# Bias lines stored by SyncE, maxima products in 32-row groups, preparation in short pieces, and new orders in a two-layer transformer kernel

**Trace summary.** How to read it: one execution, slowest core, us unless ns; L and a number is a source line. 1 busy time by engine, 2 the same in 40 slices (tenths; PEclk the granted TensorE clock), 3 DMA queues, 4 the chain that set the end, 5 groups by cost and what they waited for, 6 DMA issues and landing times.

```text
span 137.8 us, 2170 instructions; the slowest of 8 cores (130.7 to 137.8 us)
## 1 busy us (share of the span) xinstructions
PE 109.7 (80%) x751; PEld 69.1 (50%) x751; DVE 82.1 (60%) x203; ACT 66.0 (48%) x147; POOL 44.1 (32%) x65
## 2 busy tenths in 40 slices
PE   6758969570498976999793899889697976999990
PEld 1328726230484665454341345554443845887880
DVE  0329056250006797789999978887804785357782
ACT  3000497464708999777540000255676012599800
POOL 8512600000000010108999631500083030278530
PEclk9999999998569999999999779999999997799999
DMA  3999407999910000000002960004403000000004
GB/s 101 190 298 296 148 0 119 362 296 178 276 59 2 5 0 0 0 0 0 0 0 47 219 120 0 0 5 60 21 0 76 5 0 0 0 0 0 5 0 152
DMA packets 9070, 10.47 MB, mean 76 GB/s; under 512 B 6428, under 2 KB 7364, under 8 KB 8676
## 3 DMA queue, kind: packets, MB, share of 16 engines
q1 hardware_dynamic: 8148, 10.07, 30.0%
q10 hardware_dynamic: 912, 0.26, 0.9%
...
## 4 chain that ended last, share of the span: by engine, by line
PE 31%; DVE 21%; DMA 21%; ACT 16%; issue 4%; SPq 3%; POOL 2%; ACTq 1%; DVEq 0%; POOLq 0%
PE ps L1057 11%; DMA bst<-bias_lines 10%; DMA bias_lines<-lines 8%; PE ps L1189 4%; ACT prob L588 3%; PE ps L1374 3%; DMA x<-x 3%; PE ps L1375 3%; ACT wfc_s L669 3%; DVE tpn L983 2%; DVE x L931 2%; ACT prob L689 2%; PE ps L1114 2%; DVE ewl L811 2%; ACT ewh L616 2%
## 5 line engine op out<-in xcount | busy, mean ns | idle before, releaser
L453 POOL TENSOR_TENSOR rstd<-ve,neghalf 128x2 f32<-128x2 f32 x8 | 5.6, 694 | 57.2 <-DVE ve L830 57.2
L1057 PE MATMUL ps<-ewh,xh 128*128 128x512 f16 x32 | 12.6, 395 | 4.2 <-DVEq L924 2.7
L556 ACT ACTIVATE xT<-ps 128x512 f32<-128x512 f32 x4 | 2.4, 597 | 24.6 <-PE ps L1114 24.6
L1057 PE MATMUL ps<-ewh,xl 128*128 128x512 f16 x32 | 12.7, 396 | 0.0
L862 DVE TENSOR_REDUCE mx<-ps 128x8 bf16<-128x512 f32 x16 | 9.9, 684 | 4.6 <-PE ps L1057 4.6
L1057 PE MATMUL ps<-ewl,xh 128*128 128x512 f16 x32 | 12.6, 395 | 0.0
L520 POOL TENSOR_TENSOR ew_s<-prob 128x512 f32<-128x512 f32 x7 | 8.5, 1213 | 7.1 <-ACT prob L689 7.0
L1053 PE MATMUL ps<-zeros 128*128 128x512 bf16 x25 | 9.2, 479 | 1.3 <-POOL zeros L436 1.3
L1014 DVE TENSOR_TENSOR rl<-ew_s,rh 128x512 f16<-128x512 f32 x8 | 7.0, 897 | 5.2 <-POOL ew_s L520 5.1
L1189 PE MATMUL ps<-bst,con_s 128*128 128x160 f32 x16 | 5.0, 480 | 6.1 <-DMA bst<-bias_lines 6.1
L588 ACT ACTIVATE prob<-ps 128x512 f32<-128x512 f32 x16 | 8.3, 604 | 3.3 <-PE ps L1202 3.3
...
## 6 DMA issues: line engine op xcount, KB each, us to landing
ew_s<-ew SPq DMA_DIRECT2D x1, 2048.0 KB, 13.6
...
wfc_s<-wfc SPq DMA_DIRECT2D x1, 1024.0 KB, 13.3
...
bst<-bias_lines SPq DMA_DIRECT2D x2, 320.0 KB, 14.1
...
```

Source lines behind the costliest of these rows:

```text
L1057: last = pe.matmul(dst, lhsT, rhs, start=n == 0, stop=n == len(terms) - 1)
```

**Starting point.**

| what | value |
| --- | --- |
| median of 3 executions | 138.73 us (138.23 to 143.9) |
| profiled execution | 139.62 us, span of its slowest core 137.8 us |
| spans of the 8 cores | 130.7 to 137.8 us |
| busy, share of the span | PE 80%, VectorE 60%, ScalarE 48%, GpSimd 32% |
| chain that ended last | PE 31%, VectorE 21%, DMA 21%, ScalarE 16% |
| largest DMA parts of the chain | `bst` load 10%, store of the bias lines 8% |
| loads, issue to landing | experts 2 MB 13.6 us, `wp` 1 MB 9.2 us, `wfc` 1 MB 13.3 us, `bst` 640 KB in two 14.1 us |

**Task.**

```python
# L0 attention: 16 heads of 16 features, bias from a table of 32 buckets
scores = jnp.einsum('bhtd,bhsd->bhts', q, k) + bias
weights = jax.nn.softmax(scores, axis=-1)
attn = jnp.einsum('bhts,bhsd->bhtd', weights, v)
return attn @ wo
...
# L0 experts
logits = xt @ router_w + router_b
gate, idx = max and argmax of softmax(logits)
out_all = jnp.einsum('th,ehd->ted', xt, expert_w) + expert_b[None, :, :]
y = gate[:, None] * take_along_axis(out_all, idx)
...
# L1 attention: the same without the table, scores / sqrt(16), with biases
...
# L1 feed-forward
def _bitlinear(x, w_latent):
    scale = clip(mean(abs(w_latent), axis=1), 1e-05, None)
    tern = clip(round(w_latent / scale), -1.0, 1.0)
    return x @ (tern * scale).T          # value of the straight-through form
h = _bitlinear(x, w_fc) + gate * (x @ v.T @ fast_b.T @ u.T)
r = jnp.maximum(h, 0.0)
return _bitlinear(r * r, w_proj)
...
x = x + L0_xattn(layernorm(x), ctx)
x = x + L0_ffn(layernorm(x))
x = x + L1_xattn(layernorm(x), ctx)
x = x + L1_ffn(layernorm(x))
```

**Change tried.** SyncE now stores the bias lines, behind the load of the experts; before, ScalarE issued those stores. SyncE's loads stand in another order: `wfc` and `wp` come behind the bias reads, and the input comes in four transfers of one tile. The keys for the maxima products are masked for two heads instead of eight. The products run as four groups of 32 rows, each into its own bank, and the reduction takes one bank for both tiles at once. The row sums, roundings and ternary forms of the last stage are cut into pieces of their own and stand at other places in the lists. The lists of all engines, the banks and the fillings are new. The arithmetic is the same.

```diff
             HOMES[_name, _c] = [int(digit) for digit in _digits]
 
 
-FILL = {
-    ("ka0", 0): 2, ("bl", 0): 5, ("m0", 0): 2, ("m0", 1): 3, ("sa", 0): 3, ("g0", 0): 1, ("f1", 0): 4,
-    ("w1", 0): 1, ("x3", 0): 3, ("o1", 1): 1,
-}
+FILL = {("sa", 0): 7, ("x0", 0): 1, ("t0", 0): 2, ("q0", 1): 2, ("w0", 1): 2, ("x2", 1): 1, ("r1", 1): 1, ("sr", 0): 1}
 
 
 PROGRAMS = {
     "sp": """
-        ls/0 lx/0 lq0/0 lx/1 lc/0 lk0/0 le/0 bm/0 lp/0 lf/0 bt/0 lv0/0 lb/0 lk1/0 lr/0 tf/0 lv1/0 tw/0 tx/0 tg/0
-        tu/0 ya/0 yb/0 ya/1 yb/1
+        lx/0 lc/0 ls/0 lk0/0 lq0/0 lx/1 le/0 bl/0 lk1/0 bm/0 lv0/0 bt/0 lr/0 lb/0 lp/0 lf/0 lv1/0 tf/0 tg/0 tu/0
+        tw/0 tx/0 ya/0 yb/0 ya/1 yb/1
     """,
     "pool": """
-        n0a/0 n0a/1 kb0/0 n1a/0 n1a/1 kb1/0 e0/0 e1/0 e0/1 e1/1 n2a/0 n2b/0 n2b/1 n2a/1 ub/0 n3a/0 n3a/1 c2/0
-        c1/0 c3/0 c0/0 c0/1 c2/1 c1/1 ya/0 yb/0
+        n0a/0 n0a/1 kb0/0 n1a/0 n1a/1 e0/0 kb1/0 e1/0 e0/1 e1/1 n2b/0 n2a/0 n2a/1 ub/0 n2b/1 n3a/0 n3a/1 c2/0
+        c0/0 c1/0 c3/0 c0/1 c2/1 c1/1 yb/0 ya/0
     """,
     "act": """
-        bl/0 x0/0 x0/1 k0/0 q0/0 es/0 et/0 t0/0 q0/1 z0/0 st/0 t0/1 w0/0 z0/1 d0/0 v0/0 we0/0 w0/1 we1/0 v0/1
-        we2/0 d0/1 tf/0 x1/0 tw/0 we3/0 g/0 x1/1 e1/0 e0/0 g/1 h/0 e1/1 h/1 e0/1 x2/0 q1/0 x2/1 q1/1 t1/0 z1/0
-        t1/1 z1/1 w1/0 v1/0 w1/1 d1/0 d1/1 v1/1 x3/0 l/0 x3/1 c2/0 c1/0 l/1 c3/0 c0/0 c0/1 c2/1 c1/1 c3/1
+        x0/0 bl/0 q0/0 x0/1 es/0 k0/0 q0/1 t0/0 z0a/0 z0b/0 et/0 w0/0 t0/1 d0/0 v0/0 we0/0 we1/0 we2/0 z0b/1
+        z0a/1 w0/1 we3/0 x1/0 d0/1 v0/1 sf0/0 g/0 sf1/0 e0/0 x1/1 h/0 e1/0 g/1 sf2/0 sf3/0 e0/1 sp/0 e1/1 h/1
+        tg/0 tf/0 tx/0 x2/0 tw/0 q1/0 x2/1 q1/1 t1/0 z1a/0 z1b/0 t1/1 z1a/1 z1b/1 v1/0 w1/0 w1/1 d1/0 d1/1 v1/1
+        x3/0 l/0 x3/1 c2/0 c0/0 l/1 c1/0 c3/0 c0/1 c2/1 c1/1 c3/1
     """,
     "dve": """
-        n0a/0 bl/0 n0a/1 k0/0 sa/0 n0b/0 n0b/1 ka0/0 q0/0 m0/0 a0/0 q0/1 m0/1 g0/0 va0/0 d0/0 f0/0 st/0 r0/0
-        we0/0 d0/1 o0/0 n1a/0 r0/1 n1b/0 we1/0 x1/0 o0/1 a1/0 n1a/1 n1b/1 g/0 x1/1 ka1/0 g/1 we2/0 tw/0 we3/0
-        tf/0 tx/0 b/0 e2/0 e3/0 n2a/0 b/1 e2/1 n2b/0 e3/1 n2a/1 va1/0 n2b/1 g1/0 m1/0 tg/0 m1/1 f1/0 d1/0 d1/1
-        r1/0 r1/1 o1/0 n3a/0 o1/1 n3b/0 n3a/1 x3/0 n3b/1 l/0 x3/1 sr/0 c2/0 l/1 c1/0 c3/0 c0/0 c0/1 c1/1 c2/1
+        n0a/0 k0/0 sa/0 n0b/0 n0a/1 ka0/0 n0b/1 q0/0 bl/0 m0/0 q0/1 ka1/0 m0/1 a0/0 va0/0 d0/0 g0/0 f0/0 r0/0
+        we0/0 we1/0 o0/0 n1a/0 n1b/0 d0/1 x1/0 r0/1 g/0 o0/1 n1a/1 n1b/1 we2/0 x1/1 we3/0 g/1 b/0 e2/0 sf/0 sp/0
+        e3/0 n2a/0 b/1 e2/1 a1/0 n2b/0 e3/1 n2a/1 n2b/1 g1/0 m1/0 va1/0 m1/1 f1/0 tf/0 tg/0 tx/0 tw/0 d1/0 d1/1
+        r1/0 r1/1 o1/0 n3a/0 o1/1 n3b/0 n3a/1 x3/0 n3b/1 l/0 x3/1 sr/0 c2/0 l/1 c0/0 c1/0 c3/0 c0/1 c2/1 c1/1
         c3/1 yb/0 ya/0 ya/1 yb/1
     """,
     "pe": """
-        bl/0 sa/0 ka0/0 x0/0 x0/1 q0/0 m0/0 q0/1 t0/0 s0/0 z0/0 m0/1 g0/0 w0/0 s0/1 t0/1 va0/0 z0/1 d0/0 f0/0
-        v0/0 w0/1 r0/0 v0/1 d0/1 o0/0 ka1/0 r0/1 x1/0 o0/1 eb0/0 ea1/0 g/0 ea0/0 x1/1 eb1/0 h/0 g/1 ea0/1 eb0/1
-        ea1/1 eb1/1 h/1 eb2/0 b/0 ea2/0 ea3/0 eb3/0 eb2/1 b/1 ea2/1 ea3/1 eb3/1 g1/0 x2/0 va1/0 q1/0 x2/1 m1/0
-        q1/1 s1/0 t1/0 m1/1 z1/0 f1/0 t1/1 s1/1 z1/1 v1/0 w1/0 w1/1 d1/0 v1/1 d1/1 r1/0 r1/1 o1/0 o1/1 sr/0 x3/0
-        l/0 x3/1 c2/0 c1/0 l/1 c3/0 c0/0 c0/1 c2/1 c1/1 c3/1 pb/0 pa/0 yb/0 ya/0 pa/1 ya/1 pb/1 yb/1
+        sa/0 bl/0 x0/0 ka0/0 q0/0 x0/1 m0/0 q0/1 t0/0 s0/0 z0/0 ka1/0 m0/1 w0/0 va0/0 t0/1 d0/0 g0/0 v0/0 f0/0
+        r0/0 s0/1 z0/1 o0/0 w0/1 d0/1 x1/0 v0/1 r0/1 g/0 ea0/0 o0/1 eb1/0 eb0/0 ea1/0 x1/1 h/0 eb2/0 eb0/1 b/0
+        g/1 ea0/1 ea2/0 ea1/1 ea3/0 eb1/1 eb3/0 h/1 ea2/1 b/1 eb2/1 ea3/1 eb3/1 x2/0 q1/0 g1/0 x2/1 m1/0 q1/1
+        va1/0 t1/0 m1/1 s1/0 z1/0 f1/0 t1/1 s1/1 z1/1 v1/0 w1/0 w1/1 d1/0 v1/1 d1/1 r1/0 r1/1 o1/0 o1/1 x3/0
+        sr/0 l/0 x3/1 c2/0 c0/0 l/1 c1/0 c3/0 c0/1 c2/1 c1/1 c3/1 pa/0 pb/0 yb/0 pa/1 ya/0 ya/1 pb/1 yb/1
     """,
 }
 ORDERS = {e: [(w.split("/")[0], int(w.split("/")[1])) for w in text.split()] for e, text in PROGRAMS.items()}
...
 
         kraw = [sb(f"kraw{l}", [P, KT, S]) for l in range(2)]
-        kbh = 2 * [sb("kbh", [P, KT, S, 2 * PJ], BF16)]
+        kb16 = [sb(f"kb16{l}", [P, KT, S, 2], BF16) for l in range(2)]
         kbs = [sb(f"kbs{l}", [P, KT, 2, S]) for l in range(2)]
...
@@ -377,6 +376,17 @@
                         sp.dma_start(dst, src).then_inc(sem_, 16)
                 return piece
 
+            def token_tiles(c):
+                for i in range(first_tile(c), first_tile(c) + I):
+                    sp.dma_start(xs[0][:, i], x[:, i]).then_inc(ld_x[i], 16)
+
+            def lines_out(c):
+
+                sp.wait_ge(*emptied("bl", c))
+                sp.dma_start(ld16.rearrange("(a p) h -> p a h", p=JL), lines16[:]).then_inc(lines_stored, 16)
+                for half in range(2):
+                    sp.dma_start(ld32[half].rearrange("(a p) n -> p a n", p=JL), lines32[:, :, half]).then_inc(lines_stored, 16)
+
             def bias_keys(c):
 
                 sp.wait_ge(lines_stored, 48)
@@ -397,14 +407,14 @@
                 def piece(c):
                     n = FT // 2
                     ms = slice(half * n, (half + 1) * n)
-                    sp.wait_ge(tfn_ready, half + 1)
+                    sp.wait_ge(tfn_ready[half], 1)
                     sp.dma_start_transpose(tfc[:, ms].rearrange("p m k c -> p (m k) c"),
                                            flat(tfn[:, ms])).then_inc(tfc_turned, 16)
                 return piece
 
             def ternary_out(k):
                 def piece(c):
-                    sp.wait_ge(tpn_ready, k + 1)
+                    sp.wait_ge(tpn_ready[k], 1)
                     sp.dma_start_transpose(tpj[:, k], tpn[:, k]).then_inc(tpj_turned, 16)
                 return piece
 
...
@@ -459,12 +469,8 @@
                 def piece(c):
                     pool.wait_ge(ld_con, 16)
                     pool.wait_ge(kraw_ready[l], 1)
-                    if l == 1:
-                        pool.wait_ge(*emptied("m0", CH - 1, I * KT - 1))
-
-                    for m in range(KT):
-                        pool.tensor_tensor(kbh[l][:, m], bc(kraw[l][:, m], 2, 2 * PJ), bc(c_s["hmask"], 1, S),
-                                           ALU.mult).then_inc(kbh_ready[l], 1)
+                    pool.tensor_tensor(kb16[l][:], bc(kraw[l][:], 3, 2), bc(bc(c_s["smask"], 1, S), 1, KT),
+                                       ALU.mult).then_inc(kb16_ready[l], 1)
                 return piece
 
             def biased_x2(c):
@@ -528,25 +534,19 @@
 
         @block.scalar
         def _(act):
+            act.dma_start(rel_s[:], rel).then_inc(ld_rel, 16)
             act.dma_start(con_s[:], con).then_inc(ld_con, 16)
-            act.dma_start(rel_s[:], rel).then_inc(ld_rel, 16)
 
             def tables(c):
 
                 act.wait_ge(ld_con, 16)
                 act.activation(sel[:].rearrange("p m h s -> p (m h) s"), bc(c_s["minus"], 2, S), ACT.Copy).then_inc(sel_ready, 1)
 
-            def line_store(c):
+            def line_copy(c):
 
                 act.wait_ge(*filled("bl", c))
                 act.activation(lines32[:], psum("bl", c)[0:JL, 0:2 * H].rearrange("p (a n h) -> p a h n", a=2, h=2),
                                ACT.Copy).then_inc(lines32_ready, 1)
-                act.wait_ge(lines16_ready, 1)
-                act.dma_start(ld16.rearrange("(a p) h -> p a h", p=JL), lines16[:]).then_inc(lines_stored, 16)
-                act.wait_ge(lines32_ready, 1)
-                act.sem_inc(freed[HOMES["bl", c][0]], 1)
-                for half in range(2):
-                    act.dma_start(ld32[half].rearrange("(a p) n -> p a n", p=JL), lines32[:, :, half]).then_inc(lines_stored, 16)
 
             def high_x(n):
                 def piece(c):
...
@@ -581,9 +581,9 @@
                                    ACT.Copy).then_inc(emptied(f"t{l}", c)[0], 1)
                 return piece
 
-            def probabilities(l):
-                def piece(c):
-                    for r in range(PJ):
+            def probabilities(l, part):
+                def piece(c):
+                    for r in (2 * part, 2 * part + 1):
                         act.wait_ge(*filled(f"s{l}", c, r))
                         act.activation(prob[l][:].rearrange("p (m r) t -> p m r t", m=KT)[:, :, r, cols(c)],
                                        psum(f"s{l}", c, r)[:].rearrange("p (m t) -> p m t", m=KT),
...
@@ -650,31 +649,36 @@
                 act.wait_ge(*filled("h", c))
                 act.activation(ohT[:, cols(c)], psum("h", c)[0:E, 0:W], ACT.Copy).then_inc(emptied("h", c)[0], 1)
 
-            def row_sums(c):
+            def row_sums_out(c):
 
                 act.wait_ge(ld_wp, 16)
                 for k in range(KT):
-                    act.activation(flat(tfn[:])[:, 0:F], wp_s[:, k], ACT.Abs, accum_out=spj[:, k:k + 1]).then_inc(abs_sums, 1)
-                    act.wait_ge(abs_sums, k + 1)
-                act.wait_ge(ld_fc, 16)
-                for m in range(FT):
```

(149 more changed lines are left out.)

11 lines of the change are left out of this document (5 added, 6 removed).

**Estimate beforehand.** The prediction took the first attention's large bias table to bound the kernel early on. It summed 138.7 - 7.2 (landing and clock) - 3 (ternary work) + 1 (row groups, hand-overs) = 129.5 us, range 124.5 to 136 us.

**Outcome.** Faster: a run takes 6.9% less time than it did.

The changed kernel takes 129.08 us (128.25 to 129.51), before 138.75 us; the ratio is 0.931, with a 95% interval of 0.923 to 0.940. It is 9.7 us faster. The time is what the prediction said; the way to it is not. Some executions of every kernel run some per cent slower, whatever the kernel: the ratios leave them out and the median times do not, so the two can differ a little, and the profiled execution of the kernel before was one of them (139.62 us).

What follows compares the result with a forecast made beforehand.

Steps and rivals of the forecast that it cites:

- The table lands near 30.5 us instead of 36.4: First attention's bias table: with 1 MB less loaded ahead of it, worth about 5.8 us, it lands near 30.5 us.
- With the clock up, the bias products fall from 5.0 to 3.6 us: First attention on TensorE: the 16 bias products, 5.00 us with the clock at 0.71 ahead, should fall to about 3.6 us.
- Chunk 0 no longer stands behind the bias products, so the idle time fills: First attention on TensorE: chunk 0 and the expert scales leave their place behind the bias products, filling idle time; no own price.
- The 7.2 us that were priced for landing and clock: First attention: the table's earlier landing and the faster bias products together were to give about 7.2 us.
- VectorE's ternary work leaves the expert stage, and 3 us come through: Expert stage: four ternary instructions, 6.8 us, move behind the second attention's maxima; with TensorE 28.92 us busy, only about 3 us gained.
- 1 us for hand-overs and the row groups: Second attention's maxima: VectorE starts only when all four banks are full; with new hand-overs, a charge of 1 us.

**Why the time was right and half of its reasons wrong.**

**The main cause.** The kernel went from 138.75 to 129.08 us because the work around the expert stage stands in another order on TensorE, ScalarE and VectorE. On the slowest core, the stretch from the first bias product to the first expert product fell from 18.95 to 12.78 us (6.2 us), the expert stage from 31.80 to 27.53 us (4.3 us), and nothing else moved by more than 0.5 us. In the median over the cores the two are 6.1 and 2.8 us; 1.5 us of the slowest core's 4.3 is a lower clock before (31.8 us at a granted clock of 0.95, 30.3 at 1.00). The first part was taken away alone, and the second made alone. With the bias products put back ahead of chunk 0 in the changed kernel, and nothing else but what that needs, the first expert product came 19.4 us behind them instead of 12.8, and the kernel took 133.72 us. With VectorE's four ternary instructions moved late in the kernel before, and one weight load moved ahead of the transfers that wait for them, the expert stage took 27.2 us on every core instead of 30.3 or more.

**"The table lands near 30.5 us instead of 36.4": wrong.** This was the largest step, 5.8 us. In the changed kernel the table landed at 34.4 us on the slowest core and at 33.1 in the median over the cores, where the kernel before had 36.4 and 34.0. So it came 2.0 and 0.9 us earlier, and nothing waited for it: on the slowest core the first bias product ran at 36.84 us. With the bias products put first, where TensorE did wait for the table, they began 0.4 us earlier than before.

The term was mis-sized in two ways. The change leaves 1 MB less ahead of the table: two loads of 1 MB go behind it, and two of 512 KB come ahead. A load's price by its bytes was taken from one pair of landings, 5.8 us for 1 MB. With the two 1 MB loads put back ahead of the table in the changed kernel, it landed at 39.6 us in the median instead of 33.1, which is 6.5 us for 2 MB, or 3.3 us for one. And the stores could not go out at once: they landed at 20.06 us on the slowest core where 19 was expected, and 1.8 us later than before in the median (19.2 against 17.4). SyncE, ready for the next issue, waited for VectorE's copy of the lines, which stands behind chunk 0's queries (total, times and longest, in us):

```profile
SPq L386 <- DVE lines L729: 11.6, 1, 11.6
```

An estimate from these numbers is 3.3 - 1.8 = 1.5 us, beside the 0.9 measured. The queue was empty for a while ahead of the table's loads in both kernels, which a price by bytes leaves out: the slice from 16.0 to 19.2 us of the changed kernel moved 5 GB/s, and the one from 17.2 to 20.7 us of the kernel before 0 GB/s.

The Trainium skill, in the page "DMA: Bandwidth & Descriptors", section "Queues, rings and completion order", says that descriptors are consumed in ring order on each engine, and that completion is not first in, first out over what one issuing engine has issued. The trace agrees with both. The other loads of the slowest core landed in the order of their issue, at 24.2 us (key and query weights), 27.4 (`bmax`), 31.4 (value weights) and 34.4 us (the second half of the table), but the table's first half, issued behind the value weights, landed at 30.3 us, ahead of them. With the two 1 MB loads put back ahead of the table, the bias products began at 39.7 us, 3.9 us later than in the changed kernel, and the kernel took 134.92 us. So the order of loads does not bring the gain of the first attention, but it keeps the table from taking it away.

**"With the clock up, the bias products fall from 5.0 to 3.6 us": wrong.** They take 4.87 us in the changed kernel with a granted clock of 1.00 from 36.8 us on (2.4 GHz). Over the cores of the kernel before they take 4.89 to 5.01 us, with a granted clock between 0.50 (1.2 GHz) and 0.65 while they run. So the clock is worth about 0.15 us here and not 1.4; I had read 0.71, the clock of the idle time ahead of them, as the cause of their 5.00 us. What bounds the 16 small float32 products was not tested.

**"Chunk 0 no longer stands behind the bias products, so the idle time fills": right, and the true carrier.** The prediction named it, that chunk 0's attention fills the wait once it stands ahead of the products, and gave it no price of its own; it is the whole 6.2 us. TensorE was busy 27.09 us ahead of the bias products, 22.92 before. The 7.2 us that were priced for landing and clock were matched by 6.2 us from another source: that the sum came out is luck in this part. It is more than TensorE's order. With only chunk 0's attention moved forward in the lists of the kernel before, the stretch stayed at 19.8 us and the kernel took 141.34 us, in part because the table landed 1.5 us later there. The stretch fell to 13.8 us when chunk 0's outputs had banks of their own, when ScalarE had made three of four expert conversions in the wait, and when chunk 1's outputs stood behind the first expert product.

**"VectorE's ternary work leaves the expert stage, and 3 us come through": right in size and mechanism.** Moved late in the kernel before, it cut the stage by 3.1 us in the median. One count was off: only three of the four instructions stood in the stage, 5.3 us of VectorE's time, and the fourth in the second attention, where it took 0.68 us. The full change cut the median stage by 2.8 us.

**What was not named at all: ScalarE's roundings.** They take 6.4 us, and before the change they cost little where they stood: about 0.9 us of chunk 0's expert input, which was ready to be converted at 52.95 us and was begun at 53.89. Once chunk 0 comes first, with the roundings left in place in the list, they stand ahead of chunk 1's expert input: with chunk 0 put forward on three engines in the kernel before, the stretch to the experts gave 5.1 us, the expert stage grew by 5.5 us, and the kernel took 139.05 us, no less than before. Put back into the expert stage of the changed kernel, ahead of the copies that free banks and together with VectorE's part, the stage took 37.3 us and the kernel 139.35 us. The change cuts the roundings into pieces and puts them behind these copies.

**"1 us for hand-overs and the row groups": about right.** All that follows the expert stage is equal within 0.1 us on the slowest cores, and 1.1 us longer in the median over the cores (50.5 against 49.4). That 1.1 us goes with the clock: six cores of the changed kernel take 50.3 to 50.7 us at a granted clock of 0.93 to 0.97, and the two at 1.00 take 49.2. The row groups took 0.40 us for 16 products where 4 had taken 1.03 us, and VectorE's maxima began 0.5 us behind the first product in both. Neither they nor who stores the lines were run alone.

**What stays open.** With three moves on the kernel before (chunk 0's attention and first expert work ahead of the bias products, ternary forms late, roundings late) the ratio is 0.967, while the changed kernel has 0.931. The traces place 3 us of the rest: the stage is 29.4 us and not 27.5, and the stretch to it 14.0 and not 12.8. Which of the remaining differences brings these 3 us (the order of the expert products, the banks, the shorter pieces of ScalarE) wasn't tried. In the kernel before, the roundings were moved only on top of the other two moves, and the kernel before was not run with the changed kernel's loads. A wait for the table also seems to spread the cores, and the metric is the slowest: in the kernel before the bias products began between 32.1 and 36.4 us, in the changed one between 34.5 and 36.8, though the median is later.
